# Storing the one-hots of the third aggregation and loading them in the tensor product

## The edit

In agg2 alone the ring of one-hots grows from 8 to 16, in four buffers of four windows. SP stores each buffer, once its four comparisons are done, to a DRAM tensor `kept_hots` of 208 blocks; VectorE waits for the store of a buffer before it compares into it again. SP's order there is written out anew: two one-hot stores, one row store, one pair of loads per eight windows. In the tensor product VectorE's comparison is gone; SP loads each block of four one-hots (128 x 504 values) from `kept_hots`, one block ahead of need, into four buffers, and ScalarE and PE wait for that load. In agg0 and agg1 the eight buffers become slices of two.

```
+def aggregate(..., batches=(0, 0), kept_hots=None):
-    HOTS, HOT_AHEAD = 8, 6
+    HOTS, HOT_AHEAD = 8 if kept_hots is None else 16, 6
+    KEPT = HOTS // BLOCK
-        hot = [ph.sb(f"hot{r}", [Q, HOT_W]) for r in range(HOTS)]
+        hots = [ph.sb(f"hots{r}", [Q, BLOCK, HOT_W]) for r in range(KEPT)]
+        hot = [hots[r // BLOCK][:, r % BLOCK, :] for r in range(HOTS)]
+        s_stored = [ph.sem(f"stored{r}") for r in range(KEPT)]
...
                 def match(i, r):
-                    dve.tensor_scalar(hot[r % HOTS][:, :], net.iota_i[:, 0:HOT_W], net.dst_w[:, ds(WPI * i + r, 1)], None,
+                    group = (WPI * i + r) // BLOCK
+                    if kept_hots is not None and r % BLOCK == 0 and group >= KEPT:
+                        dve.wait_ge(s_stored[group % KEPT], 16 * (group // KEPT))
+                    dve.tensor_scalar(hot[r % HOTS], net.iota_i[:, 0:HOT_W], net.dst_w[:, ds(WPI * i + r, 1)], None,
                                       ALU.is_equal).then_inc(s_hot, 1)
...
-                staggered(count, (0, store), (2, load))
+                def keep_hots(g):
+                    sp.wait_ge(s_hot, BLOCK * (g + 1))
+                    sp.dma_start(kept_hots[g], hots[g % KEPT][:, :, :].rearrange("p b n -> p (b n)")).then_inc(
+                        s_stored[g % KEPT], 16)
+                if kept_hots is None:
+                    staggered(count, (0, store), (2, load))
+                else:
+                    load(0)
+                    load(1)
+                    for j in range(2 * STEPS):
+                        keep_hots(2 * j)
+                        keep_hots(2 * j + 1)
+                        if j < count:
+                            store(j)
+                        if j + 2 < count:
+                            load(j + 2)
+                    for r in range(KEPT):
+                        sp.wait_ge(s_stored[r], 16 * (WINDOWS // BLOCK // KEPT))
...
-def tensor_product_edges(net, table):
+def tensor_product_edges(net, table, kept_hots):
-    R, RW, RM, RB = 12, 6, 3, 3
+    R, RW, RM, RB = 12, 6, 3, 4
-        hot = [ph.sb(f"hot{r}", [Q, BLOCK, P]) for r in range(RB)]
+        hot = [ph.sb(f"hot{r}", [Q, BLOCK, HOT_W]) for r in range(RB)]
+        s_hot = [ph.sem(f"hot{r}") for r in range(RB)]
...
             def _(sp):
+                def load_hots(g):
+                    if g >= RB:
+                        sp.wait_ge(s_sum, BLOCK * (g - RB + 1))
+                    sp.dma_start(hot[g % RB][:, :, :].rearrange("p b n -> p (b n)"), kept_hots[g]).then_inc(s_hot[g % RB], 16)
+
+                load_hots(0)
                 for w in range(WINDOWS):
+                    if w % BLOCK == 0 and w + BLOCK < WINDOWS:
+                        load_hots(w // BLOCK + 1)
...
                     if w % BLOCK == 0:
-                        act.wait_ge(s_hot, w // BLOCK + 1)
+                        act.wait_ge(s_hot[w // BLOCK % RB], 16 * (w // BLOCK // RB) + 16)
...
+                    if w % BLOCK == 0:
+                        pe.wait_ge(s_hot[w // BLOCK % RB], 16 * (w // BLOCK // RB) + 16)
                     pe.wait_ge(s_msg, w + 1)
...
-                def match(w):
-                    if w % BLOCK == 0:
-                        if w >= RB * BLOCK:
-                            dve.wait_ge(s_sum, w - (RB - 1) * BLOCK)
-                        wide = [Q, BLOCK, P]
-                        dve.tensor_tensor(hot[w // BLOCK % RB][:, :, :], bc(net.iota_i[:, 0:P], 1, wide),
-                                          bc(net.dst_w[:, w:w + BLOCK], 2, wide), ALU.is_equal).then_inc(s_hot, 1)
...
-                staggered(WINDOWS, (18, stage), (9, match), (2, multiply), (0, add))
+                staggered(WINDOWS, (18, stage), (2, multiply), (0, add))
```

More of the change, by code:

```diff
@@ L619, with aggregate @@
 HOT_W = 126
+BLOCK = 4
 def tiles_of(table, first):
     return table[ds(P * first, P * STORE), :].rearrange("(t p) d -> p t d", p=P)
-def aggregate(net, tag, table, degrees=False, root=None, shift=None, batches=(0, 0)):
+def aggregate(net, tag, table, degrees=False, root=None, shift=None, batches=(0, 0), kept_hots=None):
     sums = D + 1 if degrees else D
@@ L1596 @@
 BL = 8
-BLOCK = 4
-def tensor_product_edges(net, table):
+def tensor_product_edges(net, table, kept_hots):
     acc = net.acc_view(2 * D)
-    R, RW, RM, RB = 12, 6, 3, 3
+    R, RW, RM, RB = 12, 6, 3, 4
     with net.phase("tp") as ph:
@@ L1618, in tensor_product_edges @@
         s_weight = [ph.sem(f"weight{r}") for r in range(RW)]
-        s_hot, s_hots, s_msg, s_sum, s_add = ph.sem("hot"), ph.sem("hots"), ph.sem("msg"), ph.sem("sum"), ph.sem("add")
+        s_hot = [ph.sem(f"hot{r}") for r in range(RB)]
+        s_hots, s_msg, s_sum, s_add = ph.sem("hots"), ph.sem("msg"), ph.sem("sum"), ph.sem("add")
         banks = net.bank
@@ L1656, in _ @@
                     for c in range(3):
-                        ins = act.activation(hots[w % RM][:, c, :], hot[w // BLOCK % RB][:, w % BLOCK, :], ACT.Copy,
+                        ins = act.activation(hots[w % RM][:, c, :], hot[w // BLOCK % RB][:, w % BLOCK, 0:P], ACT.Copy,
                                              scale=weight[w % RW][:, 4 * MUL + 1 + c:4 * MUL + 2 + c])
@@ L1665, in _ @@
                         pe.wait_ge(s_add, w - len(banks) + 1)
+                    if w % BLOCK == 0:
+                        pe.wait_ge(s_hot[w // BLOCK % RB], 16 * (w // BLOCK // RB) + 16)
                     pe.wait_ge(s_msg, w + 1)
                     m, out = msg[w % RM], banks[w % len(banks)][0:P, :].rearrange("p (b n) -> p b n", n=MUL)
-                    pe.matmul(out[:, 0:4, :], hot[w // BLOCK % RB][:, w % BLOCK, :], m[:, 0:4, :], start=True, stop=False,
+                    pe.matmul(out[:, 0:4, :], hot[w // BLOCK % RB][:, w % BLOCK, 0:P], m[:, 0:4, :], start=True, stop=False,
                               skip_group_check=True)
@@ L1724, in gnn_kernel @@
         tokens, outb = dram(nc, "tokens", [N, D]), dram(nc, "expert_rows", [2 * N + TOK_ROWS, D])
+        kept_hots = dram(nc, "kept_hots", [WINDOWS // BLOCK, Q, BLOCK * HOT_W])
         prepare(net, outb)
@@ L1768, in gnn_kernel @@
             relu_norm, two_products, net.root_loop, make_w=conv_then_lin, by=net.mean_in, keep=False, init=True)
-        aggregate(net, "agg2", table2, batches=(4 * STEPS, BATCHES - 4 * STEPS), shift=(a["L2_gnn_b_conv"], a["L2_gnn_W_lin"], a["L2_gnn_b_lin"]))
+        aggregate(net, "agg2", table2, batches=(4 * STEPS, BATCHES - 4 * STEPS), shift=(a["L2_gnn_b_conv"], a["L2_gnn_W_lin"], a["L2_gnn_b_lin"]),
+                  kept_hots=kept_hots)
         load_node_attr(net)
@@ L1802, in gnn_kernel @@
             clear=rest, clear_sums=True, after=add3)
-        tensor_product_edges(net, table3)
+        tensor_product_edges(net, table3, kept_hots)
         with ExitStack() as c4:
```

## The computation

```
edge_index = jnp.stack([src, dst])
h = relu(_layernorm(x)); x = x + _L0_gnn_ref(h, ...)   # segment sum of h[src] by dst, a dense part, mixture of experts
h = relu(_layernorm(x)); x = x + _L1_gnn_ref(h, ...)   # mean of h[src] by dst, dense parts
h = relu(_layernorm(x)); x = x + _L2_gnn_ref(h, ...)   # weighted segment sum with self loops, two dense parts
h = relu(_layernorm(x)); x = x + _L3_gnn_ref(h, ...)   # tensor product on edges, segment sum by dst
```

```
mid0 = w_a * xg0 * ea0
mid1 = w_b * einsum("euc,ec->eu", xg1, ea1) * INV_SQRT3
mid2 = (w_c * xg0)[:, :, None] * ea1[:, None, :]
mid3 = (w_d * ea0)[:, :, None] * xg1
agg = segment_sum(concat(mid0, mid1, mid2, mid3), edge_dst, num_segments=n)
```

## Baseline

| | us |
|---|---|
| median of 3 runs | 6222.15 |
| lowest and highest of the 3 | 6221.89, 6232.34 |
| span of the profiled execution, first to last instruction | 6222.9 |
| third aggregation (agg2), about | 3755 to 4810 of the span |
| tensor product, about | 4929 to 6129 of the span |

### Its profile

One profiled execution on the slowest core, in us unless ns is written; L12 is line 12 of the kernel. 1 busy time (PEld: TensorE's weight loads), 2 busy tenths in 40 slices (PEclk: granted clock), 3 DMA queues, 4 the chain that ended last, 5 costly groups with the idle time before them and its releaser, 6 DMA issues. The chain is left out here.

```text
span 6222.9 us, 94542 instructions
## 1 busy us (share of the span) xinstructions
PE 5287.1 (85%) x22327; PEld 3472.6 (56%) x22327; DVE 3828.5 (62%) x11568; ACT 1918.2 (31%) x5997; POOL 3825.9 (61%) x3961
## 2 busy tenths in 40 slices
PE   3689999895699994699999978998887799999998
PEld 2554444444488883444444444444333677777777
DVE  8745666556611114555555554555554799999997
ACT  0132222222022220422221242221000766666664
POOL 0157777770266651377777746777776377777771
PEclk9988888875799996888888877777565899999998
DMA  3145555552399982255555544554334366666664
GB/s 150 37 132 146 147 146 149 146 137 59 121 319 318 318 291 86 84 148 146 148 148 144 150 94 137 148 146 135 105 106 90 103 187 188 187 188 187 190 187 92
DMA packets 632253, 955.04 MB, mean 153 GB/s; under 512 B 203781, under 2 KB 472147, under 8 KB 631066
## 3 DMA queue, kind: packets, MB, share of 16 engines
q0 software_dynamic: 180864, 480.03, 28.2%
q1 hardware_dynamic: 444479, 458.06, 23.9%
q10 hardware_dynamic: 6460, 12.03, 0.6%
HBM read 772.58 MB, written 182.80 MB: 154 GB/s over the span
## 5 line engine op out<-in xcount | busy, mean ns | idle before, releaser
L688 POOL DMA_INDIRECT agg_msg<-table,agg_idx x2496 | 2362.0, 946 | 839.7 <-issue 677.5
L798 PE MATMUL bank<-agg_msg,agg_hot 128*125 128x256 f32 (+1 forms) x4992 | 1944.9, 506 | 299.5 <-DMA agg_msg<-table,agg_idx 179.4
L798 PEld LDWEIGHTS bank<-agg_msg,agg_hot 128*125 128x125 f32 x4992 | 979.5, 230 | 1246.8 <-DVE agg_hot L705 695.4
L717 DVE TENSOR_TENSOR acc<-acc,bank 125x256 f32 x2496 | 1050.3, 421 | 1005.3 <-PE bank L798 970.4
L1643 POOL DMA_INDIRECT tp_src<-table,tp_idx x832 | 920.5, 1106 | 294.8 <-issue 254.1
L1657 ACT ACTIVATE tp_hots<-tp_hot,tp_weight 128x125 f32<-128x125 f32 x2496 | 814.0, 390 | 391.3 <-PE bank L1672 362.5
L705 DVE TENSOR_SCALAR agg_hot<-iota_i,dst_w 128x126 f32<-128x126 f32 x2496 | 763.7, 306 | 0.0
L1672 PEld LDWEIGHTS bank<-tp_msg,tp_hots 128*125 128x125 f32 x4992 | 680.3, 189 | 47.7
L1672 PE MATMUL bank<-tp_msg,tp_hots 128*125 128x128 f32 x4992 | 685.0, 274 | 0.0
L826 ACT ACTIVATE agg_made<-bank,agg_made 128x128 f32<-128x128 f32 x786 | 289.0, 368 | 1256.8 <-PE bank L781 1255.2
L1668 PE MATMUL bank<-tp_msg,tp_hot 128*125 128x256 f32 x1664 | 558.5, 418 | 133.5 <-DVE tp_msg L1701 132.3
(11 more groups left out here) (286 smaller groups left out, 5519.4 us busy)
## 6 DMA issues: line engine op xcount, KB each, us to landing
tp_weight<-edge_rows SPq DMA_DIRECT2D x832, 130.0 KB, 2.3
edge_rows<-agg_made SPq DMA_DIRECT2D x262, 390.0 KB, 3.4
acc<-in_L_w_laid_dram SPq DMA_DIRECT2D x162, 512.0 KB
acc<-in_L_gnn_w_dram SPq DMA_DIRECT2D x162, 512.0 KB
agg_msg<-table,agg_idx POOLq DMA_INDIRECT x2496, 2.8
table<-tab_out SPq DMA_DIRECT2D x40, 625.0 KB
tp_src<-table,tp_idx POOLq DMA_INDIRECT x832
expert_rows<-prep_zero SPq DMA_DIRECT2D x5, 2500.0 KB
```

The costliest lines, as they stand in the source:

```text
L688: pool.indirect_dma_start(out=msg[PER * g + r][:, 0:D], out_offset=None, in_=table[:, :], in_offset=bass.IndirectOffsetOnAxis(ap=idx[g][:, ...
L717: dve.tensor_tensor(row, row, bank[0:P, 0:D], ALU.add).then_inc(s_add, 1)
L798: pe.matmul(net.bank[w % BANKS][0:P, 0:sums], hot[w % HOTS][:, 0:P], msg[w][:, :], start=True, stop=True).then_inc(s_sum, 1)
```

## Timing with the edit

New time over old: 0.982, so faster.

The changed kernel takes 6113.99 us (median of 4 runs, 6108.57 to 6116.26) against 6224.18 for the kernel before on the same chip (6221.89 to 6232.34): a ratio of 0.982, 95% interval 0.9806 to 0.9834, 110.2 us less. Forecast were 6113 us and 6095 to 6145. The profiled execution took 6108.57 us and spans 6106.9.

A forecast was written before the change was run, and what follows sets the result against it. VectorE's instructions were taken to bound the tensor product, GpSimd's gathers the third aggregation. The profiled span gave 6222.9 - 119.2 + 1 + 5 + 3 = 6112.7, so 6113 us, range 6095 to 6145.

The forecast's parts named there:

- The comparison: Tensor product: removing VectorE's comparison of ids saves 0.59 us at each of 202 on the path, 119.2 us.
- What is late next: Tensor product: VectorE stays the bound at 1.27 us a window, GpSimd's unheld gather at 1.25, PE at 1.09.
- rival (b): Tensor product: the multiplications held the gathers, so GpSimd keeps 1.42 us each; about 6223 us, no change; chance 0.06.
- The loads: Tensor product: 208 one-hot loads on SP's queue, 0.76 to 0.98 us each, taken as hidden; DMA share 0.87 to 0.91.
- Rival (a): Tensor product: DMA engines hold windows in part at a share of 0.89, 25 us more: 6138 us; chance 0.13.
- Rival (c): Tensor product, SP's queue: loads take the comparisons' place on the path at 1.9 us each: 6287 us; chance 0.07.
- the weights' landing: Tensor product: sign of a right forecast, weights landing within 4 us; median before 2.3, up to 0.98 later behind a load.
- The two ends: Unhidden costs: tensor product's start 1 us (0 to 2), its end 5 (0 to 12), aggregation's last windows 3 (0 to 12).
- The aggregation: Third aggregation: GpSimd's gathers set it at 1.25 us; stores and VectorE's waits cost nothing mid-stage, 3 us at its end.
- rival (d): Third aggregation: row stores hold one-hot stores, VectorE stops 6.6 us in each of 54 batches: about 6470 us; chance 0.02.
- four windows of slack: Third aggregation, ring of 16: one-hot stores land 4 to 4.5 windows, some 5 us, before VectorE wants their buffers.
- What was taken as unchanged: Node stage behind the tensor product, to the end of the span: forecast difference 0.

The follow-up runs named there:

- e4_compare: Changed kernel with the comparison put back on VectorE into a tile nothing reads, loads and stores kept: 6237.17 us, ratio 1.0003 to the kernel before.
- e1_neither: Changed kernel without one-hot stores, loads or comparisons in the tensor product, one-hots zero, aggregation ring of 8: 6116.1 us, ratio 0.9815 to the kernel before.
- e3_twice: Changed kernel with each block of one-hots loaded a second time into an unread tile: 6129.35 us, ratio 0.9835 to the kernel before.
- e8_more: Changed kernel with each block of one-hots loaded two and a half times, extras into unread tiles: 6121.76 us, ratio 0.9841 to the kernel before.
- e5_ring8: Changed kernel with the third aggregation's ring of one-hots left at 8 instead of 16: 6115.92 us, ratio 0.9823 to the kernel before.
- e2_stores: Changed kernel keeping the third aggregation's stores, but its tensor product compares ids as before and loads no one-hots: 6230.61 us, ratio 1.0005 to the kernel before.
- e7_pads: Changed kernel with padding edges' sources spread over rows 0, 10, 20 and so on instead of row 0: 6044.51 us, ratio 0.9709 to the kernel before.
- e10_single: Changed kernel's tensor product without two-SBUF-input VectorE instructions: multiplications become tensor_scalar, a PSUM copy lengthens windows; 6462.62 us, one run.
- e9_best: Changed kernel with padding rows spread and the tensor product's gathers reading indices in place, without VectorE's index copies: 6034.3 us, ratio 0.9693 to the kernel before.

## Afterwards

### Why the prediction came out right

**The comparison.** Shown. 202 x 0.59 = 119.2 us were forecast, 116.3 found up to the aligned add, and 1.3 of the missing 2.9 lie in that add itself, which already came late (2.55 us after the one before it). e4_compare gives all of it back, and e1_neither has the same gain, to some 2 us, without the transfers. Pricing from start to start was the right choice: the bar of 0.66 would have given 133 us.

**What is late next.** Right in its result, and VectorE is the reason: at the end of the changed kernel, when the last gather has been issued (at 6005.73) and VectorE waits for none, its windows are no shorter than in mid-stage:

```profile
6011.74 0.68 DVE L1742 TENSOR_TENSOR acc<-acc,bank 125x512 f32 x1
6012.34 0.29 DVE L1727 TENSOR_TENSOR tp_msg<-tp_weight,tp_src 128x128 f32<-128x128 f32 x1
6012.54 0.56 DVE L1729 TENSOR_TENSOR tp_msg<-tp_weight,tp_src 128x384 f32<-128x384 f32 x1
6013.01 0.68 DVE L1742 TENSOR_TENSOR acc<-acc,bank 125x512 f32 x1
```

So 1.27 us is VectorE's own sum, with GpSimd's 1.25 just under it. The mean gather came to 0.968, as assumed, so rival (b) did not occur; but the assumption's reason (the comparison held them) was too narrow: see the last section.

**The loads.** The share was forecast at 0.87 to 0.91 and is 0.87. Rival (a) took 0.89 for a share at which windows are held; in e3_twice and e8_more windows begin to grow only between 0.97 and 1.01, so it falls. Rival (c) falls with them: two and a half loads a block still fit. The blocks landed in 4.0 us in the median. Of the weights' landing, named as a sign, the changed kernel's trace gives no figure; from 5300 to 5900 us it was 2.2 us in the median before and 3.1 in e1_neither, without the loads. By the Trainium skill, page "DMA: Bandwidth & Descriptors", section "Queues, rings and completion order", each DMA engine consumes the descriptors of one queue in ring order. ScalarE's waits for weights, 1.6, 43.2 and 126.6 us with one, two and two and a half loads a block, fit that, but DMA engines that are full would give them too. In the changed kernel's mid-stage six buffers covered what delay there was.

**The two ends.** Forecast were 3 us in the aggregation and 1 at the start; first to last add, the aggregation came out 4.1 us longer, and from there to the first add of the tensor product 0.1. In seven profiles with the stores and the old padding this aggregation takes 1047.9 to 1050.7 us, in the two without stores 1045.3 and 1047.3, so the 3 us fit. The padded end became 4.7 us longer (forecast 5), but that this is the loads' price is not shown: the last 21 adds take 42.5 us without any load (e1_neither), 42.1 with the tensor product of before (e2_stores), and 42.5 with all loads in e5_ring8. As far as is known, that size was met by luck. The prediction put this slow end down to late weights; e7_pads shows that gathers which read one row over and over make it slow. They were as slow before the change: 160 us of DMA time per MB (2.15 MB in 71.8% of 30 x 16 us, 6088 to 6118 us).

**The aggregation.** No idle time before L712, so rival (d) did not occur. Its price was wrong all the same: it charged each stop of VectorE in full, and e5_ring8, where 70.5 us of such stops occur in 440, loses nothing. The doubling of the ring, on which I rested four windows of slack, isn't needed for the time.

**What was taken as unchanged.** The stage behind the tensor product has the same code in both kernels and was 8.3 us shorter in the profiled execution. Its granted clock (last number but two), before, after, and in e7_pads:

```profile
6129.50:6222.90 93.40, 79.54 (x600) 77.10 (x600) 63.19 (x150) 45.97 (x200) 0.00 (x0) 0.81 0.21 70
```
```profile
6021.84:6106.90 85.06, 70.64 (x600) 67.95 (x600) 62.48 (x150) 46.00 (x200) 0.00 (x0) 0.89 0.23 76
```
```profile
5948.40:6040.40 92.00, 77.52 (x600) 74.86 (x600) 63.14 (x151) 45.99 (x200) 0.00 (x0) 0.83 0.21 71
```

The stage's length goes with PE's mean granted clock, between 1.2 GHz (0.5) and 2.4 GHz (1). It isn't set by the slow end alone: in e7_pads PE was busy 27.55 of the 28 us up to the stage, and the clock is lower than in the changed kernel. Over the eleven profiles of all kernels but e10_single it takes from 82.5 us (e9_best, clock 0.90) to 99.4 us (e3_twice, 0.75), and 87.3 us at 0.86 in e2_stores, whose tensor product and last stage are those of the kernel before. So the 8.3 us lie within what this stage varies by, and no run shows them to be an effect of the change; what sets the clock there stays open.

**How close it came.** Forecast were 110.2 us less, and the medians differ by 110.2. That the tenths agree is luck: the profiled spans differ by 116.0, 8.3 of it in this last stage, and the interval is some 9 us either way. What the runs bear out is the price of the comparison, to 3 us, and that the transfers cost a few us at most.

### What to carry to other kernels

Price an instruction on the engine that is always busy by what it adds from start to start, and look for what comes next by the pace of each other engine when nothing holds it: here 1.27 against 1.25 us said that the whole comparison could be won and no more. An engine that idles almost half of a stage could catch up with 70.5 us of new waits in 440 (e5_ring8), so count its idle time before charging a stop. Padding is work too: where padded entries all point at one row, spread them.

### What the hardware showed that I had not expected

- **One row gathered 128 times is slow.** 164 us of DMA time per MB against 54 with the rows spread, 66.5 us of this kernel's span (6106.9 and 6040.4), though its last stage was 6.9 us longer there.
- **The DMA share was usable close to 1.0 here.** At 310 GB/s and 0.97 VectorE's windows kept their length, though ScalarE waited 43.2 us for weights in 600; at 333 GB/s and 1.01 VectorE lost its first 3.8 us. The slow end has a share of 0.74 at 119 GB/s: the share alone doesn't tell how much can still be moved.
- **Gathers run in step with VectorE.** From 4929 to 5800 us of the changed kernel 681 gathers were issued and 676 products made, and the five between stay five (at 4980 us 38 and 33), though there are twelve buffers; a gather lengthens by what VectorE adds to its window, be it a comparison (0.59 us) or a memset (0.47). The Trainium skill, page "SBUF — State Buffer", section "Who interferes with whom", names VectorE instructions with two SBUF inputs, and those in a two-port mode. The memset, which has no input, does it as well, and e10_single shows both behaviours with equal instructions; in which mode either ran no run shows. The cause is open, and it cost nothing here, since VectorE sets the pace.
- **Bars of VectorE vary, its pace doesn't.** In the middle of the stage the add's bar was 0.67 us before, 0.71 after and 0.67 again in e7_pads with the same loads; from add to add a plain window is 1.27 us in all three.
